# Attention on TensorE: query and key projections moved ahead of the contexts within a slot

**Profiler page.** One profiled execution on the slowest core, in us unless ns is written; L12 is line 12 of the kernel. 1 busy time (PEld: TensorE's weight loads), 2 busy tenths in 40 slices (PEclk: granted clock), 3 DMA queues, 4 the chain that ended last, 5 costly groups with the idle time before them and its releaser, 6 DMA issues.

```text
span 1089.9 us, 20994 instructions
## 1 busy us (share of the span) xinstructions
PE 892.0 (82%) x6059; PEld 714.4 (66%) x6059; DVE 797.5 (73%) x3228; ACT 678.1 (62%) x1923; POOL 597.1 (55%) x669
## 2 busy tenths in 40 slices
PE   3231259999979999999999999999999615999991
PEld 3121147777757888888778887787877514777771
DVE  6888738888847666667776677767777766888883
ACT  7221147777756877777777777677776304777771
POOL 1256625666665444454456754576756751666554
PEclk9655569999989999999999999999999856999996
DMA  9914726777645000000004000000000002777764
GB/s 325 353 43 143 286 77 228 239 243 261 206 142 192 2 2 2 2 2 2 1 2 170 17 12 2 2 16 17 11 2 17 26 30 75 239 238 245 265 220 145
DMA packets 58593, 122.67 MB, mean 113 GB/s; under 512 B 8296, under 2 KB 33264, under 8 KB 51568
## 3 DMA queue, kind: packets, MB, share of 16 engines
q1 hardware_dynamic: 47760, 100.38, 27.0%
q0 software_dynamic: 9984, 20.73, 5.6%
q10 hardware_dynamic: 736, 0.22, 0.1%
HBM read 77.67 MB, written 43.63 MB: 111 GB/s over the span
## 4 chain that ended last, share of the span: by engine, by line
PE 69%; DVE 14%; POOL 7%; issue 6%; ACT 2%; DMA 1%; POOLq 0%; DVEq 0%; SPq 0%; ACTq 0%
PE pair L791 9%; PE pair L809 9%; PE pair L843 7%; PE pair L820 7%; PE pair L731 4%; PE pair L732 4%; PE pair L733 4%; PE pair L700 3%; PE pair L702 3%; PE pair L701 3%; PE pair L711 3%; PE pair L712 3%; PE pair L719 3%; POOL pair_out L526 2%; POOL lists L518 2%
## 5 line engine op out<-in xcount | busy, mean ns | idle before, releaser
L573 POOL TENSOR_TENSOR big<-big,row_rec 128x256 f32<-128x256 f32 (+1 forms) x256 | 206.4, 828 | 224.0 <-DVE row_rec L1630 223.6
L1035 ACT ACTIVATE big<-xg_mem,neg_max 128x128 f32<-128x128 f32 (+1 forms) x512 | 226.8, 444 | 138.0 <-DVE neg_max L1571 138.0
L526 POOL DMA_INDIRECT pair_out<-yout_mem,row_i x184 | 189.5, 1030 | 154.7 <-DVE yout_mem L1499 111.0
L1571 DVE CUSTOM_DVE_ANT_0 xg_mem<-pair,later 128x128 f32<-128x128 f32 (+1 forms) x512 | 152.4, 354 | 82.5 <-PE pair L791 82.5
L518 POOL DMA_INDIRECT lists<-rec,pos_i x128 | 129.9, 1015 | 96.0 <-DVE pos_i L1256 61.7
L954 ACT ACTIVATE big<-pair,bias_at 128x512 f32<-128x512 f32 x184 | 126.8, 689 | 72.4 <-PE pair L702 68.4
L1480 DVE TENSOR_TENSOR ring_lo<-big,ring_hi 128x512 fp32r<-128x512 f32 x184 | 127.5, 694 | 53.1 <-ACT ring_hi L959 42.9
L791 PE MATMUL pair<-xg_mem 64*128 64x256 f32 (+1 forms) x1024 | 119.0, 351 | 0.5 <-DVE neg_max L1571 0.5
L791 PEld LDWEIGHTS pair<-xg_mem 64*128 64x128 f32 x1024 | 88.7, 187 | 39.8 <-issue 31.9
L843 PE MATMUL pair<-ident,big 128*128 128x128 f32 x768 | 106.6, 276 | 2.4 <-POOL big L573 2.3
L1035 ACT ACTIVATION_READ_ACCUMULATOR big<-xg_mem,neg_max 128x1 f32 x512 | 95.6, 187 | 0.0
(11 more groups left out here) (268 smaller groups left out, 2006.5 us busy)
## 6 DMA issues: line engine op xcount, KB each, us to landing
wring_mem<-wrec SPq DMA_DIRECT2D x46, 1024.0 KB, 6.9
lists<-empty SPq DMA_DIRECT2D x46, 264.0 KB, 5.1
xg_mem<-lists SPq DMA_DIRECT2D x46, 264.0 KB, 2.8
stage_mem<-pair_out SPq DMA_DIRECT2D x14, 512.0 KB, 7.5
wrec<-wring_mem SPq DMA_DIRECT2D x4, 1024.0 KB, 10.1
wrec<-att_w SPq DMA_DIRECT2D x4, 1024.0 KB, 11.1
pair_out<-yout_mem,row_i POOLq DMA_INDIRECT x184
x_tok<-in_x SPq DMA_DIRECT2D x4, 512.0 KB, 11.0
```

Of the source, the lines that this page charges most:

```text
L526: G.indirect_dma_start(pair_out[:, :], to, yout[n % 2][:, q, :], None).then_inc(y_stored[n % 2], 16)
L573: last = G.tensor_tensor(p_sb[k][:, :, cols], p_sb[k][:, :, cols], r, ALU.mult)
L1035: last = A(p_sb[k][:, j, cols], s_sb[k][:, j, cols], ACT.Exp, bias=neg_max[:, k, j, t:t + 1], scale=-1.0, accum_out=row_sum[:, k, j, t:t + 1])
L1571: last = V.tensor_tensor_reduce(s_sb[k][:, j, cols], s_bank[j][:, cols], later[:, cols], 1.0, 3e38, ALU.add, ALU.min, accum_out=neg_max[:, ...
```

**Timings so far.**

| | before |
|---|---|
| median of 3 runs | 1092.05 us (1091.56 to 1092.82) |
| profiled execution | 1091.99 us, span 1089.9 us |
| PE busy | 892.0 us (82%) |
| DVE busy | 797.5 us (73%) |
| ACT busy | 678.1 us (62%) |
| POOL busy | 597.1 us (55%) |

**Reference program.**

```python
def attn(x):
    k, v = split((x @ w_kv_down) @ w_kv_up)         # 16 heads of 64
    q = (x @ w_q).reshape(16, 256, 16, 64)
    att = softmax(where(causal, einsum("bqhd,bkhd->bhqk", q, k) * 64 ** -0.5, -inf))
    return einsum("bhqk,bkhd->bqhd", att, v).reshape(16, 256, 1024) @ w_out

def ffn(x):                                         # 8 experts of 128 -> 512 -> 128
    comb = weights_of_the_two_nearest_experts(x)    # hyperbolic distance to centroids
    h = gelu(einsum("bnd,edf->bnef", x, W1) + b1)
    return einsum("bne,bned->bnd", comb, einsum("bnef,efd->bned", h, W2) + b2)

x = x + 0.5 * ffn(layernorm(x))
x = x + attn(layernorm(x))
x = x + 0.5 * ffn(layernorm(x))
```

**Patch.** In a slot PE issues the projections of unit i+4 directly behind the scores, ahead of the contexts and the output projection (and of the counting of positions, in the few slots that have it); before, they came behind the output projection. The waits are the same ones, at the new place. Apart from this, the number of stored blocks that the fetches of the second pass wait for is worked out from the token groups that scattered the tokens: for the third fetch (tiles 16 to 23) it becomes 21 blocks in place of 19, the others stay.

```diff
@@ -303,7 +303,12 @@
         STEPS = BLOCKS * FC
 
 
-        GROUP_BLOCKS = [[(TOP * P * (t0 + m) - E) // BLOCK + E for t0, m in gs] for gs in BACK_GROUPS]
+        def begun(f, tile):
+
+            end = min(t0 + m for t0, m in TOKEN_GROUPS[f] if t0 + m >= tile)
+            return (TOP * P * end - E) // BLOCK + E
+
+        GROUP_BLOCKS = [[begun(f, t0 + m) for t0, m in gs] for f, gs in enumerate(BACK_GROUPS)]
 
 
         FETCH_AT = [n + XR + 2 for n in GROUP_BLOCKS[0]]
@@ -790,6 +795,17 @@
                             m = qk_sb[k][j * HD:(j + 1) * HD, :]
                             last = T.matmul(s_bank[j][:, dst], m[:, q0:q0 + P], m[:, SEQ:SEQ + keys], start=True, stop=True)
                     last.then_inc(s_mm, 1)
+                if live(i + 4):
+                    n, b, h = i + 4, (i + 4) // PAIRS, (i + 4) % PAIRS
+                    if h == 0:
+                        pe.wait_ge(x_lo_done, b + 1)
+                    if n == 0:
+                        pe.wait_ge(gelu_done, STEPS)
+                    if n > 0:
+                        pe.wait_ge(qk_done, n)
+                    three_passes(qk_bank[:, 0:SEQ], [m[:, h * P:(h + 1) * P] for m in wq_hl], x_hl[b % 2])
+                    three_passes(qk_bank[:, SEQ:], [m[:, h * P:(h + 1) * P] for m in wuk_hl], x_hl[b % 2]) \
+                        .then_inc(qk_mm, 1)
                 g = counted(i)
                 if g is not None:
                     positions_two(g, i)
@@ -820,17 +836,6 @@
                         last = T.matmul(o_bank[:, t * P:(t + 1) * P], ctx_sb[k][:, t * P:(t + 1) * P], w_out_sb[:, h, :],
                                         start=h == 0 and t == 0, stop=h == PAIRS - 1, skip_group_check=True)
                     last.then_inc(o_mm, 1)
-                if live(i + 4):
-                    n, b, h = i + 4, (i + 4) // PAIRS, (i + 4) % PAIRS
-                    if h == 0:
-                        pe.wait_ge(x_lo_done, b + 1)
-                    if n == 0:
-                        pe.wait_ge(gelu_done, STEPS)
-                    if n > 0:
-                        pe.wait_ge(qk_done, n)
-                    three_passes(qk_bank[:, 0:SEQ], [m[:, h * P:(h + 1) * P] for m in wq_hl], x_hl[b % 2])
-                    three_passes(qk_bank[:, SEQ:], [m[:, h * P:(h + 1) * P] for m in wuk_hl], x_hl[b % 2]) \
-                        .then_inc(qk_mm, 1)
                 if live(i + 1):
                     n, k = i + 1, (i + 1) % 2
                     pe.wait_ge(pn_done, n + 1)
```

**Predicted.** The prediction took PE as the attention stage's bottleneck, movable only through its waits. It summed 1092.05 - 3.5 (contexts' wait) + 1 (tight slots) - 0.25 (not explained) to about 1089.3 us, range 1084.5 to 1095.0.

**After the run.** Change in run time: +2.0%.

The kernel takes 1113.78 us (median of 4 runs, 1112.63 to 1114.62), and the kernel before 1092.07 us (the three times given above and one more, 1091.56 to 1092.82): ratio 1.0198, 95% interval 1.0180 to 1.0215. It is 21.7 us slower. The number of instructions is the same (20994), and the mean granted clock differs by no more than 0.001 (0.914 before, 0.915 after; 1.00 up to 500 us of the attention and 0.99 on average behind that, in both).

What follows compares the result with a forecast made beforehand.

Steps and rivals of the forecast that it cites:

- Its work does not change, only its order, so the time can move only by PE's waits: Attention stage: PE, busy 9 tenths in nearly every slice, keeps its work, so only its waits can change the time.
- What there was to win: Before the contexts PE idled 12.4 us in 18 places; projections cover at most about 10 us, 3 to 4 us kept.
- Most of what the contexts win comes back as a wait of the next projections: Late DVE also delays maxima, exponentials and ACT's projection copy in the next slot; only 3 to 4 of 12.4 us kept.
- What it costs by the wait for ACT's copy of the projections before: Projections moved ahead of the contexts need ACT's earlier copy (L1056); 1 us lost in tight slots.
- a slack of 0.08 us: In a plain slot, ACT's copy ends at 604.10 and the moved projections would start at 604.18.
- The way to the other side: No slack remains: 128 slots each wait 0.05 us or more for L1056, 6.4 us, no gain kept: 1098.5 us.
- its chance of 0.18 for a slower kernel: Whole kernel: chances 0.48 for faster by over 0.2%, 0.34 within, 0.18 slower.
- The later third fetch: Pass two's third fetch waits for 21 stored blocks, not 19; DVE's 8.66 us idle absorbs it: at most 1 us, likeliest nothing.
- 1092.05 - 3.5 + 1 - 0.25: Whole kernel: start 1092.05 us, 3.5 kept before contexts, 1 lost in tight slots, 0.25 subtracted unexplained; about 1089.3 us.

**Why the prediction was wrong.**

**The main cause.** The change adds one change of the array's shape to every slot. The scores use TensorE as 64*128 and the contexts as 128*64, all other matmuls of a slot as 128*128. With the projections between the two, the first projection matmul takes 0.32 us in place of 0.12, and what stood behind the contexts (the output projection, 0.64 us) still pays for its own entry. That makes a plain slot (one without values, turning of tokens or routing) 3.84 us long in place of 3.65, and 128 slots x 0.2 us are about 25 us. The kernel lost 21.7 us (1092.07 to 1113.78); what makes up the difference stands under the sum below. With the projections placed behind the contexts instead, still ahead of the output projection and so with three changes of shape as before the change, the kernel took 1092.56 us, ratio 1.0001. With the output projection in the gap in their place it took 1107.91 us, with half of the projections there 1107.70 us, at the same 3.84 to 3.85 us per plain slot. With key projections inside the contexts, which makes five changes, it took 1136.84 us. With contexts widened to 128*128 (heads not separated, so only a measurement), the projections in front of them or behind the output projection gave nearly the same plain slot, 4.14 and 4.17 us (as a whole 1162.14 and 1152.68 us; some 8 of these 9.5 us are a wait for DVE's copy of the values, 0.5 us in each of the 16 sequences).

The Trainium skill, page "TensorEngine Tiling (Array Packing)", section "Tiling Modes", says: "Changing tiling mode (not just tile) drains the TensorE". The traces agree as far as they reach: the weight load, which inside a group of projections starts 0.11 us ahead of its matmul, starts with it at a change of shape. The extra time is about the load's own length, 0.20 us at a load of 0.19 for the full shape and 0.15 us at 0.14 for the contexts' half shape. These are only two sizes, and whether it is the load alone, or also an emptying of the array, no run here separates.

**"Its work does not change, only its order, so the time can move only by PE's waits": this step failed.** The time moved by 0.2 us per slot with no wait behind it; PE's busy time grew from 892.0 to 918.0 us with the same instructions. The trace of the kernel before already hinted at it: 4 matmuls of the output projection, which follow a group of another shape, take 0.64 us in the chain, and the 6 transposes, with as many columns each and behind a group of their own shape, take 0.66.

**What there was to win: there, but sized too small.** The forecast saw that PE idled before the contexts and took 3 to 4 us of the 12.4 us up to 860 us as kept. Over the whole attention this wait was 15.8 us in 20 places and fell to 8.5 us. That it is DVE's copy of the transposed probabilities that the contexts wait for, one such place of the trace before bears out: the copy ends at 509.56 + 0.54 = 510.10, and the contexts start at 510.20:

```profile
509.56 0.54 DVE L1640 COPY yout_mem<-pair 128x384 f32<-128x384 f32 x1
...
510.20 0.87 PE L809 MATMUL pair<-yout_mem,work 128*64 128x256 f32 x8 [0.26 <-issue]
```

A sequence without routing pieces takes 34.69 us in place of 32.96, 1.73 us more. In the eleven sequences with routing pieces the kernel lost 13.2 us, where 1.73 us each would be 19.0, so 5.8 us came back. With only half of the projections moved, 8.5 us came back by the same sum (8.9 lost in place of 11 x 1.58, its loss in a sequence without such pieces), though the wait fell less, to 10.6 us. So the fall of this wait alone does not explain what came back, and the rest stays open.

**"Most of what the contexts win comes back as a wait of the next projections": this step did not hold either.** PE won 7.3 us before the contexts and waited only 1.7 us for ACT's copy of the projections, in 7 places (and 1.3 us for POOL). This was not what turned the sign.

**What it costs by the wait for ACT's copy of the projections before: right in size.** The forecast allowed 1 us for a slack of 0.08 us; PE waited the 1.7 us just named. The way to the other side that it described, 0.05 us or more of this wait in every slot (1098.5 us), did not happen. That was the only path it described for its chance of 0.18 for a slower kernel, so that chance earns no credit for the outcome. What the forecast had not named is that PE now meets DVE's copy of the values, which DVE makes behind its copy of the contexts and so later than before. The next values start 0.06 us behind its end, and their first matmul takes 0.33 us in place of 0.23. This lengthens two slots of a sequence: the plain sequence is 34.69 us long, against 34.54 with half of the projections moved, where that matmul takes its 0.23 us. Over 16 sequences that is some 2.4 us of the loss.

**The later third fetch: right.** The forecast charged it with 1 us at most, likeliest nothing. DVE idled 3.91 us before the last addition in place of 8.66, and the kernel that has the later fetch but three changes of shape is as fast as the one before.

**The sum.** 1092.05 - 3.5 + 1 - 0.25 lacked the term for the changes of shape. The traces put it together like this: 16 sequences x 1.73 us are 27.7 us lost, of which some 2.4 us are the late copy of the values and the rest the changes of shape; 1.0 us more was lost up to the end of the first of them, 5.8 us came back in the eleven sequences with routing pieces, and 0.2 us behind the attention. That makes 22.7 us, and the span grew by 22.6. The sign was wrong because of the one missing term and not because of the sizes of the others.

**What to carry to other kernels.**

In an order of matmul groups, count the changes of array shape (the `64*128`, `128*64`, `128*128` of the profile), and see that groups of one shape stand side by side: each entry that could be measured cost 0.15 to 0.2 us here, on an engine that was over 9 tenths busy in this stage. To fill a wait of PE in front of a group of narrow shape, take work of the same shape or accept the price in every slot; a wait of 15.8 us in 20 places does not pay for 128 changes. "The same instructions in another order" does not mean the same PE time: compare the first matmul of a group with its others in the chain.

**What the runs showed of the hardware that I had not expected.**

- The entry costs the same for a group of 3 and of 6 matmuls (0.2 us; plain slot 3.85 and 3.84 us). It was 0.20 us into 128*128 (loads of 0.19 us) and 0.15 us into 128*64 (loads of 0.14 us). The scores were entered from 128*128 in every order, so no run shows their entry.
- Eight context matmuls of shape 128*64 took 0.80 us with the entry; as 128*128, with the same streamed columns, 1.50 us with the entry and 1.31 without. In the order of the kernel before this made it 60 us slower (1152.68 us), although a slot then has one change of shape fewer.
- The page of the profile shows the price as busy time of PE (892.0 to 918.0 us) and as no wait of PE.
